# A modulated attention and expert kernel: another order of reads and modulation rows at its head, with idle transposes ahead

### What is the reference?

```python
# x: 8 x 512 x 256 (8 batches), c: 8 x 256, wmod: 256 x 1536; all float32
mod = (silu(c) @ wmod).reshape(8, 6, 1, 256)
sa, ca, ga, sb, cb, gb = (mod[:, i] for i in range(6))
ga, gb = (sign(g) * max(abs(g), 0.25) for g in (ga, gb))
h = layernorm(x) * (1 + ca) + sa
x = x + ga * attention(h, Wq, bq, Wk, bk, Wv, bv, ...)  # linear attention, chunks of 128, 2 heads, decays
h = layernorm(x) * (1 + cb) + sb
x = x + gb * experts(h, router_w, gate_w, up_w, down_w)  # top 4 of 32 experts
```

### Which lines change?

TensorE begins with 40 transposes of the identity into a bank that nobody reads. x of batch 0 is read before the modulation weights, whose part for the gate comes as a read of its own; the other reads are issued once x has landed, and the weights of the last three modulation rows come last among them. VectorE normalises batch 0 before it copies the shift and scale columns. The value row of batch 0 is spread over the partitions by a product with a broadcast column of the identity instead of a store and a read. The products for the last three rows come behind the values of step 0, and VectorE turns them into rows behind the normalising for step 1.

```diff
@@ SyncE
                 sp.dma_start(cT_sb[:, :, :], cT).then_inc(c_loaded, 16)
-                sp.dma_start(wmod_sb[:, :, 0:3 * D], wmod[:, :, 0:3 * D]).then_inc(wmod_loaded, 16)
                 sp.dma_start(x_all[:, 0:NC, :], x[0].rearrange("(c p) f -> p c f", p=P)).then_inc(x_loaded, 16)
-                sp.dma_start(wmod_sb[:, :, 3 * D:6 * D], wmod[:, :, 3 * D:6 * D]).then_inc(wmod_loaded2, 16)
+                sp.dma_start(wmod_sb[:, :, 0:2 * D], wmod[:, :, 0:2 * D]).then_inc(wmod_loaded, 16)
+                sp.dma_start(wmod_sb[:, :, 2 * D:3 * D], wmod[:, :, 2 * D:3 * D]).then_inc(wmod_loaded1, 16)
+                sp.wait_ge(x_loaded, 16)
                 sp.dma_start(bqk_sb[:, :], bqk).then_inc(loaded, 16)
...
                 sp.dma_start(rw_sb[:, :, :], rw).then_inc(loaded, 16)
+                sp.dma_start(wmod_sb[:, :, 3 * D:6 * D], wmod[:, :, 3 * D:6 * D]).then_inc(wmod_loaded2, 16)
...
                 sp.wait_ge(mod_stored, 16)
-                load_fmod(0)
                 load_fmod(1)
                 sp.wait_ge(rows8_ready, 1)
@@ TensorE
+                pe.wait_ge(pool_made, 5)
+                for n in range(WARM):
+                    pe.transpose(bank[7][:, 0:P], ident[:, :], ident[:, :])
                 pe.wait_ge(constants, 1)
...
                 ins.then_inc(cols_mm, 1)
-                for i, (at, n) in enumerate(((2 * D, D), (3 * D, 2 * D), (5 * D, D))):
+
+                def rows_of(where, at, n):
                     for kt in range(KT):
-                        ins = pe.matmul(bank[4 + i][0:NB, 0:n], c_act[:, 1, kt, :], wmod_sb[:, kt, at:at + n],
+                        ins = pe.matmul(where[0:NB, 0:n], c_act[:, 1, kt, :], wmod_sb[:, kt, at:at + n],
                                         start=kt == 0, stop=kt == KT - 1)
                     ins.then_inc(rows_mm, 1)
-                    if i == 0:
-                        transpose_input(0)
-                        pe.wait_ge(wmod_loaded2, 16)
+                pe.wait_ge(wmod_loaded1, 16)
+                rows_of(bank[4], 2 * D, D)
+                transpose_input(0)
+                pe.wait_ge(gate_rows_ready, 1)
+                pe.matmul(bank[5][:, :], ident[0:NB, 0:1].broadcast_to([NB, P]), mod8[:, 0:2, :].rearrange("p a b -> p (a b)"),
+                          start=True, stop=True).then_inc(fmod_spread, 1)
...
                         project(s, 1)
-                        pe.wait_ge(rows8_ready, 1)
                     if f:
...
                             ins.then_inc(v_done, 1)
+                    if f and not a:
+                        pe.wait_ge(wmod_loaded2, 16)
+                        rows_of(bank[7], 3 * D, 2 * D)
+                        rows_of(bank[6], 5 * D, D)
+                    if a and not r:
+                        pe.wait_ge(rows8_ready, 1)
                     if a:
                         scores(s, par, 0)
@@ VectorE
                 input_stats(0, 0, False)
+                input_rsqrt(0)
+                normalise_input(0, 0)
                 dve.wait_ge(cols_mm, 1)
...
-                input_rsqrt(0)
-                normalise_input(0, 0)
...
-                dve.wait_ge(rows_mm, 3)
-                gate(1, bank[6][0:NB, 0:D], 4)
-                pre.then(dve.tensor_scalar(mod8[:, 2, :], bank[5][0:NB, D:2 * D], 1.0, None, ALU.add))
-                dve.tensor_copy(mod8[:, 3, :], bank[5][0:NB, 0:D]).then_inc(rows8_ready, 1)
+                dve.wait_ge(fmod_spread, 1)
+                dve.tensor_copy(fmod[:, 0, :, :].rearrange("p a f -> p (a f)"), bank[5][:, :]).then_inc(fmod_loaded[0], 16)
                 dve.wait_ge(fmod_loaded[0], 16)
                 dve.tensor_tensor(wvb[:, 0, :, 0:D], wv_sb[:, :, :], fmod[:, 0, 0:1, :].broadcast_to([P, KT, D]), ALU.mult)\
                     .then_inc(wvb_ready, 1)
+
+                def later_rows():
+                    dve.wait_ge(rows_mm, 3)
+                    gate(1, bank[6][0:NB, 0:D], 4)
+                    pre.then(dve.tensor_scalar(mod8[:, 2, :], bank[7][0:NB, D:2 * D], 1.0, None, ALU.add))
+                    dve.tensor_copy(mod8[:, 3, :], bank[7][0:NB, 0:D]).then_inc(rows8_ready, 1)
...
                     if f and n:
                         normalise_input(s + 1, (s + 1) % NB)
+                        if not a:
+                            later_rows()
```

More of the change, by code:

```diff
@@ L25 @@
 NO_ROW = 1 << 20
+WARM = 40
 LN_EPS = 1e-5
@@ L357, in build @@
         wmod_loaded2 = sem("wmod_loaded2")
+        wmod_loaded1 = sem("wmod_loaded1")
+        fmod_spread = sem("fmod_spread")
         wvb_ready = sem("wvb_ready")
```

### Where does the old version spend its time?

The page is one execution under the profiler, slowest core; times in us unless marked ns, Lnnn a source line. Parts: engine busy times, 40 slices in busy tenths (PEclk is TensorE's granted clock), DMA queues, the critical chain, the costliest instruction groups (busy, mean ns, idle before and its releaser), DMA issues.

```text
span 567.9 us, 12834 instructions
## 1 busy us (share of the span) xinstructions
PE 461.7 (81%) x2716; PEld 368.9 (65%) x2717; DVE 388.8 (68%) x1412; ACT 297.5 (52%) x951; POOL 328.4 (58%) x330
## 2 busy tenths in 40 slices
PE   4899998979898988367643699999989999999940
PEld 3367666656666666265532598897878878788830
DVE  4437789867989887877582255555757776777764
ACT  1273776845776757434720266565545555565620
POOL 2002205778477777477557777665647574766640
PEclk9979999989999989777986699999989999999975
DMA  7396122535163313854423765668768795967635
GB/s 254 96 274 187 57 89 77 215 87 221 34 234 120 142 67 113 218 161 162 133 73 108 243 196 182 194 202 281 259 237 270 246 315 183 331 197 244 203 104 175
DMA packets 60694, 101.94 MB, mean 180 GB/s; under 512 B 10731, under 2 KB 44536, under 8 KB 60208
## 3 DMA queue, kind: packets, MB, share of 16 engines
q1 hardware_dynamic: 37808, 46.71, 28.3%
q0 software_dynamic: 13888, 33.85, 16.5%
q10 hardware_dynamic: 8960, 20.97, 10.6%
HBM read 59.21 MB, written 46.47 MB: 186 GB/s over the span
## 4 chain that ended last, share of the span: by engine, by line
PE 44%; DVE 16%; DMA 13%; issue 11%; POOL 7%; ACT 5%; SPq 1%; POOLq 1%; ACTq 1%; DVEq 0%
PE bank L609 12%; DMA shared<-routed_rows 8%; PE bank L622 7%; PE bank L1022 5%; POOL routed_rows L784 5%; PE bank L600 4%; PE bank L1055 3%; ACT shared L877 2%; POOL weighted_rows L458 2%; PE bank L618 2%; DMA weighted_rows<-shared 2%; PE bank L1002 2%; PE bank L982 2%; DVE stats L1461 2%; DMA out<-rows_mem 1%
## 5 line engine op out<-in xcount | busy, mean ns | idle before, releaser
L458 POOL DMA_INDIRECT weighted_rows<-shared x160 | 159.2, 995 | 81.0 <-issue 54.2
L784 POOL DMA_INDIRECT routed_rows<-rows_mem,slot_u x128 | 131.8, 1030 | 49.5 <-issue 48.9
L609 PE MATMUL bank<-gu_sb,shared 128*128 x640 | 137.3, 338 | 19.8 <-DVE shared L474 18.3
L609 PEld LDWEIGHTS bank<-gu_sb,shared 128*128 128x128 f32 x640 | 103.5, 195 | 24.7 <-issue 23.1
L622 PE MATMUL bank<-shared 96*128 x320 | 98.6, 390 | 0.0
L535 ACT ACTIVATE shared<-bank 128x96 f32<-128x96 f32 x160 | 40.0, 250 | 110.2 <-PE bank L609 107.1
L474 DVE COPY shared<-bank 128x256 f32<-128x256 f32 x160 | 67.4, 421 | 40.2 <-PE bank L600 39.6
L545 ACT ACTIVATE shared<-bank,shared 128x256 f32<-128x256 f32 x160 | 75.7, 473 | 23.1 <-PE bank L622 6.0
L482 DVE TENSOR_TENSOR shared<-bank,shared 128x96 f32<-128x96 f32 x160 | 41.2, 257 | 58.7 <-ACT shared L535 54.2
L600 PE MATMUL bank<-ident,shared 128*128 128x128 f32 x320 | 63.7, 281 | 17.4 <-DMA shared<-routed_rows 17.3
L600 PEld LDWEIGHTS bank<-ident,shared 128*128 128x128 f32 x320 | 44.7, 145 | 37.5 <-issue 16.2
(11 more groups left out here) (207 smaller groups left out, 768.6 us busy)
## 6 DMA issues: line engine op xcount, KB each, us to landing
shared<-routed_rows SPq DMA_DIRECT2D x160, 129.0 KB
rows_mem<-weighted_rows ACTq DMA_DIRECT2D x32, 512.0 KB
routed_rows<-rows_mem SPq DMA_DIRECT2D x1, 4128.0 KB, 24.2
x_all<-in_x SPq DMA_DIRECT2D x8, 512.0 KB, 6.2
out<-rows_mem ACTq DMA_DIRECT2D x16, 256.0 KB, 2.6
gu_sb<-in_gu SPq DMA_DIRECT2D x4, 960.0 KB, 9.0
shared<-in_dw SPq DMA_DIRECT2D x2, 1536.0 KB, 12.6
weighted_rows<-shared POOLq DMA_INDIRECT x160
```

The lines of the kernel that those rows point to most:

```text
L458: pool.indirect_dma_start(out=weighted, out_offset=bass.IndirectOffsetOnAxis(ap=dest[:, q:q + 1].bitcast(U32), axis=0), in_=ye[:, q, :], i ...
L609: ins = pe.matmul(bank[2 + p1][:, 0:2 * I], xeT[:, p1, kt, :], gu_sb[:, bass.ds(known[q - 1 + FETCH], 1), kt * 2 * I:(kt + 1) * 2 * I] .re ...
L784: pool.indirect_dma_start(out=routed, out_offset=bass.IndirectOffsetOnAxis(ap=slot_u[:, par, u:u + 1], axis=0), in_=rows[:, par, c, k, :], ...
```

### How long did it take before?

| | before |
|---|---|
| time, median of 3 runs (lowest to highest) | 566.83 us (565.77 to 568.78) |
| the profiled execution's own time | 569.65 us |
| its span | 567.9 us |
| mean granted TensorE clock | 0.922 |
| busy: PE, DVE, ACT, POOL | 81%, 68%, 52%, 58% |
| the fill of `routed`, issue to landing | 24.2 us |

### What happened to the run time?

Run time went up by 1.3%.

The changed kernel is slower: 574.4 us, median of 4 runs (569.81 to 577.96), against 566.47 us for the kernel before, median of 4 (565.77 to 568.78); the ratio is 1.0132, with a 95% interval of 1.0081 to 1.0182. Timed again beside the experiments, it took 573.16 us (569.56 to 577.85) against 568.11 us, a ratio of 1.0105 (1.0013 to 1.0197). Ratios and intervals leave out single runs over 1.5% above the fastest of the same kernel (one of four with the late fill alone, two of ten with transposes in the gap, two of 19 of the kernel before); medians and ranges are of all runs.

What follows compares the result with a forecast made beforehand. The prediction took one chain of waits, from the read of x to the first value product, to bound the kernel's head. It summed 566.8 + 1.7 (later third value product) + 1.5 (clock) = 570.0 us, range 564.8 to 573.5.

Steps and rivals of the forecast that it cites:

- The head's gain: At the head, up to the first value product: first values at 18.5 us, step 0 about 3.8 us earlier.
- The late fill and the read behind it: Ahead of the third value product: fill issued near 37.8 us instead of 24.53, scaling at 62.6, product 1.7 us later.
- The fallen clock: At the third value product: TensorE idles some 5 us and its granted clock may fall; 1.5 us added.
- The sum: Whole kernel: 566.8 + 1.7 for the later product + 1.5 for the clock = 570.0 us.
- The strongest way to the other side: In step 2: batch 2's read is served beside the fill, lands in time, 3.8 us are kept; time 563.0 us.

### Why the prediction had the direction and missed the size

**The main cause** is one read in a queue. The change makes three modulation rows only behind the normalising for step 1; SyncE waits for them before it issues a 4.1 MB fill, and the fill went out at 36.46 us instead of 24.53. The value row of batch 2 is read behind that fill in the same queue, and the read landed half a us after the fill, before and after the change. Before, the row was scaled into the weights at 49.35 us with more than 11 us to spare; after, at 63.57 us, and TensorE's third value product, batch 2's, started at 64.98 us instead of 62.19. With only this read put ahead of the fill, and all else of the change kept, the product started at 57.94 us and the kernel took 566.85 us, where the changed kernel took 573.16 us on the same chip; with only SyncE's reads and fill made late in the kernel before, that kernel took 573.95 us, 1.05% more than without (0.1 to 2.0% by the interval).

**The head's gain: right.** The prediction had the first values at 18.5 us and step 0 some 3.8 us earlier. They came at 18.01 us, against 22.47 before, and the normalising for step 1 5.2 us earlier; in three other traces with the change the first values came at 18.86 to 18.97 us. No run parted the pieces of the change. In the first trace of the changed kernel 1.6 of the 4.5 us are there when the transposes of batch 0 begin (11.18 us against 12.75), and the other 2.9 arise between these and the first projections (14.47 against 18.93), where the late row products, 4.36 us of TensorE, stood before. The gain bought nothing, because the third value product waited for another thing than the chain that was shortened.

**The late fill and the read behind it: right in kind, too small.** The forecast took the 24.8 us from issuing the fill to scaling the weights as fixed and had scaling at 62.6 us. The fill went out 1.3 us earlier than forecast (36.46 us against 37.8), but the stretch took 27.1 us, since the fill itself took 26.4 us to land instead of 24.2 and the read landed right behind it. So the third value product came 2.8 us later than before, not 1.7.

**The fallen clock: right in kind, too small.** The forecast added 1.5 us for it, from four products that took 1.72 us in one step and 3.41 in another (the granted clock was 1.00 and 0.52 there, so they do show the two levels). TensorE idled 6.6 us, its granted clock fell to 0.5 (1.2 of 2.4 GHz), and the product took 6.69 us instead of 3.69; the start of step 3 shows 2.05 us of that. An attempt to hold the clock with 48 idle transposes in the gap left 2.7 us idle, the product still took 5.43 us, and the time stayed at 574.15 us.

**The sum: the step that failed.** The forecast added 1.7 us for the later product and 1.5 us for the clock, and carried these 3.2 us to the end of the kernel unchanged, with nothing for what lies behind step 2. Both terms were too small: they measured 2.79 and 2.05 us, so step 3 began 4.84 us late. With the two put right the sum is 571.6 us, still inside the range; what took the time out of it arose later, behind the start of step 3. The measured loss is 1.32% of 566.47 us, 7.5 us (4.6 to 10.3 by the interval), so some 2.7 us of it stood at nothing in the sum. Nor did the delay of step 3 pass on unchanged: in the first trace 2.9 of the 4.84 us were left where the second turn of expert blocks begins, in a second trace 3.7 of 5.98. From there to the last group of stores the blocks took 246.1 and 244.2 us against 240.5 before. The same stretch took 238.4 us with only SyncE's reads and fill late and 242.7 with the transposes in the gap, so what makes it longer stays open.

That the median fell outside the range is within the spread of the runs. The upper bound of 573.5 us lay 0.9 us under the median of 574.4, the runs of the changed kernel lie 8 us apart, and in a second series the kernel took 573.16 us, 6.0 us over the kernel before (0.7 to 11.2), just inside.

**The strongest way to the other side: no.** The read was not served beside the fill; it landed 26.41 us after its issue, half a us behind the fill. With the read moved ahead of the fill the third value product came 4.25 us earlier than before the change, about as that case had it, yet the median was 566.85 us and not 563.0, so even then no more than 3.0 us of the head's gain reached the end, by the interval, in the typical run. Carrying a shift of step 2 to the end unchanged failed here too; where it is lost isn't shown.

### What carries over to other kernels?

A shorter path at the head is worth what the next thing that gates the same engine leaves of it: before moving work back, follow what waits for it, and then what stands behind that wait on the same issuing engine. Here three rows that nothing needed before step 2 held back a 4 MB fill, and the fill held back a read that was needed. Small reads with a deadline are issued ahead of bulk transfers without one, and a wait in an issuing engine's program is a wait for all that follows it.

### What did the runs show of the hardware?

The fill landed in 24.2 us in the kernel before, in 24.8 with it made late alone, and in 26.4, 26.5, 26.5 and 27.2 us in the traces that hold the change: moved to another time, the same transfer did not keep its duration. Why is not shown.

A 256 KB read issued on the same queue 0.55, 2.2 or 2.6 us behind the 4.1 MB fill landed 0.5 to 0.6 us after it each time, so 22.5 to 26.4 us after its own issue, while a 512 KB read issued 0.48 us ahead of the fill landed in 6.3 us.

The granted clock fell from 1.00 to 0.5 at different times after TensorE went idle: after 2.3 us in the first trace of the change, 5.2 us in the second, 2.2 us with the late fill alone, and after the whole 2.7 us that the 48 transposes had left, at 66.1 us, just as the product began. An idle gap of that length thus cost a product of 3.69 us another 1.74 us.
